# Merging one probability tile of each last-block unit by an accumulating DMA instead of summing it on TensorE

### Which function is being tuned?

```python
xn = _layernorm(x)                                   # x: (1, 2048, 512)
q = (xn @ Wq).reshape(b, t, KV, G, D)                # KV = 4, G = 4, D = 32
k, v = (xn @ Wk).reshape(b, t, KV, D), (xn @ Wv).reshape(b, t, KV, D)
scores = einsum('bqhgd,bkhd->bhgqk', q, k) / sqrt(D)
w = softmax(where(causal_mask, scores, -inf))        # the sums of its rows are what the change is about
s = einsum('bhgqk,bkhd->bqhgd', w, v).reshape(b, t, H * D) @ Wo
g = silu(xn @ W.T + b + top-2-gated low-rank update of 8 experts)
out = x + s * g
```

### What was edited?

Step i = 8 of the units with j = 3 is no longer reduced on TensorE; VectorE adds it. In the same units step i = 4 is left out of VectorE's additions: GpSimd issues a DMA that adds its probability buffer onto that of step i = 3, once the exponentials of 4 are made and the values product of 3 is done. Step 3 (the receiver) is then added by VectorE not in its place but behind step 10. So VectorE makes 11 additions in such a unit as before, now in the order 0+12, 1, 2, 5, 6, 7, 8, 9, 10, 3, 11 instead of 0+12, 1, 2, 3, 4, 5, 6, 7, 9, 10, 11 (step 12 is the first masked one). The buffers of 3 and 4 are held for longer, there are seven probability buffers instead of six, given out by when they come free, and three stacks of queries instead of four, each loaded once the scores of three units before are done. The second buffer of the output stage, `x_re1`, now lies over probability buffers and is loaded once the attention is done.

```diff
--- before.py
+++ after.py
@@ -135,9 +135,9 @@
 
 
         sbk = ExitStack()
-        NP_SLOT = 6
+        NP_SLOT, NQ = 7, 3
         k_stack = [sb(f"k_stack{s}", [KROWS, T], F32R, sbk) for s in range(2)]
-        q_stack = [sb(f"q_stack{j}", [KROWS, G, TB], F32R, sbk) for j in range(NB)]
+        q_stack = [sb(f"q_stack{n}", [KROWS, G, TB], F32R, sbk) for n in range(NQ)]
         prob = [sb(f"prob{s}", [P, G, TB], F32, sbk) for s in range(NP_SLOT)]
         acc = [sb(f"acc{s}", [P, G, TB], F32, sbk) for s in range(2)]
         sumT = sb("sumT", [P, TB // D, D], F32, sbk)
@@ -151,8 +151,9 @@
         sbk.close()
 
         sc = ExitStack()
-        x_re = [sb(f"x_re{s}", [P, TT, E], F32, sc) for s in range(2)]
+        x_re = [sb("x_re0", [P, TT, E], F32, sc)]
         y_s = [[sb(f"y_s{s}{n}", [P, KV, TB], F32R, sc) for n in "hl"] for s in range(2)]
+        x_re.append(sb("x_re1", [P, TT, E], F32, sc))
         o_st = [sb(f"o_st{s}", [P, E], F32, sc) for s in range(4)]
         sc.close()
 
@@ -168,7 +169,7 @@
             "norm_chain norm_made bound_chain flag_made "
             "range_loaded range_scored range_link causal_made range_reduced shift_made shift_stored "
             "k_loaded0 k_loaded1 v_ready "
-            "scored exp_done mask_done pv_done added sum_done sums_taken rec_made rec_spread y_made stacks_made "
+            "scored exp_done mask_done pv_done added merged sum_done sums_taken rec_made rec_spread y_made stacks_made "
             "yh_ready yl_ready s_done s_gated o_made"
         ).split():
             S[name] = sem(name)
@@ -188,7 +189,7 @@
             return [0, d, 1, d + 1, 2, d + 2, d + 3] + full[3:]
 
         BATCH = 2
-        EXTRA = (8,)
+        MERGED = {NB - 1: (3, 4, 10)}
         steps = [(h, j, i) for h in range(KV) for j in range(NB) for i in order(j)]
         NS = len(steps)
 
@@ -211,7 +212,7 @@
         def sum_on_pe(k):
 
             _, j, i = steps[k]
-            return diag(k) >= (1 if j else TT - 1) or (j == NB - 1 and i in EXTRA)
+            return diag(k) >= (1 if j else TT - 1) 
 
         def first_on_pe(k):
 
@@ -229,7 +230,7 @@
 
         def held(k):
 
-            return prob[round_of[k] % NP_SLOT], (0 if diag(k) == TT - 1 else first_q(k))
+            return prob[slot_of[round_of[k]]], (0 if diag(k) == TT - 1 else first_q(k))
 
 
         events = []
@@ -255,17 +256,45 @@
                 return to.rearrange("p (g t) -> p g t", g=g1 - g0)
             return to.rearrange("p (g t) -> p g t", g=1)[:, :, first_q(k):TB]
 
-        masks, adds, mm, aa = [], [], 0, 0
+        masks, mm = [], 0
         for k in range(NS):
             mm += diag(k) >= 0
-            aa += (not sum_on_pe(k)) and (steps[k][2] > 0 or steps[k][1] == 0)
             masks.append(mm)
 
-            adds.append(aa + (steps[k][2] == 0))
-
-        def summed_before(k):
-
-            return [n for n in range(k) if unit(n) == unit(k) and not sum_on_pe(n)]
+        def receiver(k):
+            return steps[k][1] in MERGED and steps[k][2] == MERGED[steps[k][1]][0]
+
+        def merged(k):
+            return steps[k][1] in MERGED and steps[k][2] == MERGED[steps[k][1]][1]
+
+        def step_of(u, i):
+            return steps.index((u // NB, u % NB, i))
+
+        merges = [(step_of(u, MERGED[u % NB][0]), step_of(u, MERGED[u % NB][1]))
+                  for u in range(KV * NB) if u % NB in MERGED]
+        merge_no = {k: n for n, ab in enumerate(merges) for k in ab}
+
+
+        add_order = []
+        for u in range(KV * NB):
+            own = [k for k in range(NS) if unit(k) == u and not sum_on_pe(k) and not merged(k) and not receiver(k)]
+            if u % NB in MERGED:
+                a, _, behind = MERGED[u % NB]
+                own.insert(own.index(step_of(u, behind)) + 1, step_of(u, a))
+            add_order.append(own)
+        adds, aa = {}, 0
+        for own in add_order:
+            for n, k in enumerate(own):
+                aa += n > 0 or steps[k][1] == 0
+                adds[k] = aa + (n == 0)
+
+
+        free_at, slot_of, held_before = [0] * NP_SLOT, [], []
+        for m, ks in enumerate(rounds):
+            s = min(range(NP_SLOT), key=lambda n: free_at[n])
+            held_before.append(max([n for n in range(m) if slot_of[n] == s], default=None))
+            slot_of.append(s)
+            free_at[s] = m + (9 if receiver(ks[0]) else 8 if merged(ks[0]) else 4)
 
         range_steps = [(j, i) for j in range(NB) for i in range(TT * (j + 1))]
         NR = len(range_steps)
@@ -359,24 +388,27 @@
                 sp.wait_ge(S["scored"], events_to(steps.index((h, j, order(j)[-1]))))
 
             for h in range(KV):
-                if h >= 2:
-                    scored_to(h - 2, NB - 1)
-                for row, part in enumerate((0, 1, 0)):
-                    sp.dma_start(k_stack[h % 2][row * D:(row + 1) * D, :].bitcast(F32), k_scr[part, h]
-                                 ).then_inc(k_loaded[h % 2], 16)
                 for j in range(NB):
-                    if h:
-                        scored_to(h - 1, j)
+                    n = h * NB + j
+                    if n >= NQ:
+                        scored_to((n - NQ) // NB, (n - NQ) % NB)
+                    if j == 0:
+                        for row, part in enumerate((0, 1, 0)):
+                            sp.dma_start(k_stack[h % 2][row * D:(row + 1) * D, :].bitcast(F32), k_scr[part, h]
+                                         ).then_inc(k_loaded[h % 2], 16)
                     for row, part in enumerate((0, 0, 1)):
-                        sp.dma_start(q_stack[j][row * D:(row + 1) * D, :, :].bitcast(F32),
+                        sp.dma_start(q_stack[n % NQ][row * D:(row + 1) * D, :, :].bitcast(F32),
                                      q_scr[part, h, :, :, j * TB:(j + 1) * TB]
                                      .rearrange("g d t -> d g t")).then_inc(q_loaded[j], 16)
-                    sp.dma_start(q_stack[j][SUM_ROWS:KROWS, :, :].bitcast(F32), shift_scr[j, h]
+                    sp.dma_start(q_stack[n % NQ][SUM_ROWS:KROWS, :, :].bitcast(F32), shift_scr[j, h]
                                  ).then_inc(q_loaded[j], 16)
 
 
             sp.wait_ge(S["scored"], NEV)
             for j in range(2):
+                if j:
+                    sp.wait_ge(S["pv_done"], N_ROUNDS)
+                    sp.wait_ge(S["added"], max(adds.values()))
                 sp.dma_start(x_re[j][:, :, :], x_t[j]).then_inc(xre_loaded[j], 16)
             for t in range(NT):
                 sp.wait_ge(S["o_made"], t + 1)
@@ -462,6 +494,13 @@
                     pool.affine_select(out=p, in_=p, compare_op=ALU.is_ge, fill=0.0, base=0,
                                        pattern=[[0, G], [1, P]], channel_multiplier=-1
                                        ).then_inc(S["mask_done"], 1)
+                if merged(k):
+
+                    to = merges[merge_no[k]][0]
+                    pool.wait_ge(S["exp_done"], events_to(k))
+                    pool.wait_ge(S["pv_done"], round_of[to] + 1)
+                    pool.dma_start(held(to)[0][:, :, :], held(k)[0][:, :, :], accum_op=ALU.add,
+                                   max_dma_last_dim=4 * G * TB).then_inc(S["merged"], 16)
 
 
             for j in range(NB):
@@ -533,13 +572,15 @@
             stage_a(NB - 1, False, True)
 
             for e, (m, k, g0, g1) in enumerate(events):
-                if m >= NP_SLOT and e == first_event[m]:
-
-
-                    act.wait_ge(S["pv_done"], m - NP_SLOT + 1)
-                    freed = [n for n in rounds[m - NP_SLOT] if not sum_on_pe(n)]
-                    if freed:
-                        act.wait_ge(S["added"], adds[freed[-1]])
+                if held_before[m] is not None and e == first_event[m]:
+
+
+                    act.wait_ge(S["pv_done"], held_before[m] + 1)
+                    for n in rounds[held_before[m]]:
+                        if merged(n):
+                            act.wait_ge(S["merged"], 16 * merge_no[n] + 16)
+                        elif not sum_on_pe(n):
+                            act.wait_ge(S["added"], adds[n])
                 p, c0 = held(k)
                 act.wait_ge(S["scored"], e + 1)
                 a(p[:, g0:g1, c0:c0 + TB - first_q(k)], score_out(e), ACT.Exp, scale=SCALE
@@ -684,7 +725,7 @@
                     pe.wait_ge(S["f_taken"], (NB - 1) * TT + e - 1)
                 if e >= NRING:
                     pe.wait_ge(S["exp_done"], e - NRING + 1)
-                last = mm_(score_out(e), k_stack[h % 2][:, i * P:(i + 1) * P], q_stack[j][:, g0:g1, first_q(k):TB],
+                last = mm_(score_out(e), k_stack[h % 2][:, i * P:(i + 1) * P], q_stack[unit(k) % NQ][:, g0:g1, first_q(k):TB],
                            start=True, stop=True)
                 last.then_inc(S["scored"], 1)
 
@@ -716,7 +757,7 @@
             def end_sums(k):
 
                 u = unit(k)
-                pe.wait_ge(S["added"], adds[k])
```

(27 more changed lines are left out.)

### Where does the old version spend its time?

One profiled execution on the slowest core, in us unless ns is written; L12 is line 12 of the kernel. 1 busy time (PEld: TensorE's weight loads), 2 busy tenths in 40 slices (PEclk: granted clock), 3 DMA queues, 4 the chain that ended last, 5 costly groups with the idle time before them and its releaser, 6 DMA issues.

```text
span 540.5 us, 8730 instructions
## 1 busy us (share of the span) xinstructions
PE 512.6 (95%) x3324; PEld 315.7 (58%) x3324; DVE 382.3 (71%) x448; ACT 345.1 (64%) x694; POOL 118.2 (22%) x103
## 2 busy tenths in 40 slices
PE   6998999999995999999999999999999999998997
PEld 5787888888873445454444444444444444546885
DVE  6476374464241879898878897978997888997554
ACT  4432342423304889898789798789798888895220
POOL 2560000000022322301320302330302330308440
PEclk9799999999997999999999999999999999998999
DMA  7870320501429621007212008203001000012552
GB/s 229 325 301 4 117 79 0 187 7 51 144 57 220 154 49 37 25 0 160 55 27 54 7 2 179 60 1 61 1 18 44 1 1 1 1 66 111 176 175 97
DMA packets 23578, 44.38 MB, mean 82 GB/s; under 512 B 2768, under 2 KB 3792, under 8 KB 23120
## 3 DMA queue, kind: packets, MB, share of 16 engines
q1 hardware_dynamic: 23536, 43.82, 28.3%
HBM read 28.87 MB, written 14.94 MB: 81 GB/s over the span
## 4 chain that ended last, share of the span: by engine, by line
PE 85%; DVE 6%; DMA 2%; issue 2%; ACT 2%; SPq 1%; POOL 0%; DVEq 0%; POOLq 0%; ACTq 0%
PE banks L687 27%; PE banks L711 22%; PE banks L602 11%; PE banks L744 9%; PE banks L619 8%; PE banks L708 4%; PE banks L721 3%; PE banks L572 2%; DVE acc L965 1%; ACT prob L545 1%; DMA g_all<-in_wq 1%; DMA q_stack<-shift_scr 1%; DVE sumT L973 1%; PE banks L588 1%; DVE meanvar L794 1%
## 5 line engine op out<-in xcount | busy, mean ns | idle before, releaser
L545 ACT ACTIVATE prob<-banks 128x512 f32<-128x512 f32 (+1 forms) x560 | 274.8, 616 | 54.0 <-PE banks L687 52.1
L965 DVE TENSOR_TENSOR acc<-acc,prob 128x2048 f32<-128x2048 f32 (+1 forms) x84 | 198.2, 2359 | 14.1 <-ACT prob L545 5.6
L687 PE MATMUL banks<-q_stack,k_stack 98*128 98x512 f32 (+1 forms) x560 | 154.9, 415 | 7.5 <-DMA q_stack<-shift_scr 7.4
L687 PEld LDWEIGHTS banks<-q_stack,k_stack 98*128 98x128 f32 x560 | 100.5, 190 | 93.1 <-ACT prob L545 56.4
L711 PE MATMUL banks<-prob,v_all 128*32 128x512 f32 (+3 forms) x1280 | 137.1, 533 | 7.4 <-DVE sumT L973 7.4
L462 POOL TENSOR_SCALAR_AFFINE_SELECT prob<-prob 128x512 f32<-128x512 f32 x64 | 70.7, 1116 | 237.3 <-ACT prob L545 237.3
L711 PEld LDWEIGHTS banks<-prob,v_all 128*32 128x32 f32 x1280 | 35.1, 109 | 64.1 <-issue 31.4
L965 DVE TENSOR_TENSOR acc<-prob 128x2048 f32<-128x2048 f32 (+1 forms) x16 | 34.4, 2148 | 1.0 <-POOL prob L462 1.0
L973 DVE STREAM_TRANSPOSE sumT<-banks 128x512 f32<-128x512 f32 x16 | 11.5, 717 | 32.1 <-PE banks L721 32.1
L708 PE MATMUL banks<-prob,ones 128*32 128x128 f32 (+3 forms) x352 | 28.4, 394 | 0.0
L619 PE MATMUL banks<-wT_h,xT_h 128*128 128x512 f32 x64 | 25.8, 403 | 0.0
(11 more groups left out here) (137 smaller groups left out, 593.4 us busy)
## 6 DMA issues: line engine op xcount, KB each, us to landing
q_stack<-q_scr SPq DMA_DIRECT2D x48, 256.0 KB
x_re<-in_x SPq DMA_DIRECT2D x4, 1024.0 KB, 6.2
out<-o_st SPq DMA_DIRECT2D x16, 256.0 KB, 2.0
x_all<-in_x SPq DMA_DIRECT2D x3, 1024.0 KB, 16.5
k_stack<-k_scr SPq DMA_DIRECT2D x12, 256.0 KB, 7.0
x_all<-in_x SPq DMA_DIRECT2D x4, 256.0 KB, 3.4
g_all<-in_wq SPq DMA_DIRECT2D x1, 1024.0 KB, 7.5
g_all<-in_wT SPq DMA_DIRECT2D x1, 1024.0 KB, 14.0
```

The costliest lines, as they stand in the source:

```text
L545: a(p[:, g0:g1, c0:c0 + TB - first_q(k)], score_out(e), ACT.Exp, scale=SCALE).then_inc(S["exp_done"], 1)
L687: last = mm_(score_out(e), k_stack[h % 2][:, i * P:(i + 1) * P], q_stack[j][:, g0:g1, first_q(k):TB], start=True, stop=True)
L965: v.tensor_tensor(to[:, :, q0:TB], before[:, :, q0:TB], p[:, :, c0:c0 + TB - q0], ALU.add).then_inc(S["added"], 1)
```

### What were the times without the change?

| what | value |
|---|---|
| median of 3 runs | 541.67 us (540.48 to 542.41) |
| profiled execution | 542.18 us, span 540.5 us |
| TensorE matmul busy | 512.6 us (95%) |
| VectorE busy | 382.3 us (71%) |
| ScalarE busy | 345.1 us (64%) |
| GpSimd busy | 118.2 us (22%) |
| mean granted TensorE clock | 0.984 |
| chain that ended last | PE 85%, DVE 6%, DMA 2%, issue 2%, ACT 2% |
| additions into `acc` (L965), 100 | 2.36 us mean of the 84 onto `acc`, 2.15 us of the 16 that start a unit |

### What was predicted before the run?

VectorE was taken to have the least room at the end of a head's last unit; late sums of 3 x 2.35 + 3.1 = 10 us gave a forecast of 551.5 us, between 546 and 557.

### Faster or slower?

New time over old: 1.039, so slower.

The changed kernel takes 563.03 us (558.77 to 563.63) against 541.08 us of the kernel before beside it: 1.039 times the time, 95% interval 1.033 to 1.045, 22 us slower. The forecast was 551.5 us, between 546 and 557.

The account below looks back on a forecast made before the run.

Parts of the forecast that it names:

- VectorE's idle time: In each last unit, VectorE has nothing to add after 0+12, 1 and 2 until step 5 is made: 4 us idle.
- The delay of the sums: At a last unit's end, TensorE takes VectorE's sums at 252.8 us, 2.35 us later than before; counted three times.
- The last head: In the last head, the final three additions already take 8.06 us, making the delay about 3.1 us there.
- The clock: Behind TensorE's wait for the sums: the prediction named no clock change, only a delay that stays.
- The sum: Over the four last units: 3 x 2.35 + 3.1 = 10 us slower.
- What was taken to be free: Merging DMA, some 14 us from step 4 to its use, lands in time; the query loads are early enough.
- The rival of a gain: VectorE's additions run closer to the exponentials, sums ready for TensorE: 3.5 us all gained, 538.2 us; chance of faster 0.08.

### Why was the prediction wrong in size and right in direction?

The main cause of the 22 us is one wait with a second bill. In each last unit VectorE idles 4.2 us, because the additions of steps 3 and 4, 2.36 us each, were taken out where it had next to no backlog; it hands over the sums late, TensorE stands idle for them, and its granted clock then falls from 2.4 to 1.2 GHz for the 5 us behind the wait. Filling the wait with useless products kept the clock up and gave 552.83 us against 563.03: so about 10 us are the clock, and the remaining 12 us (552.83 against 540.76 of the kernel before) are the late sums.

- **VectorE's idle time: right.** The prediction said that VectorE would be through with its first three additions, find nothing until step 5 was made, idle for 4 us and end the unit's additions late. Measured: 4.24 us idle, and the last addition 3.92 us later from the start of the unit than before (31.49 against 27.57 us). Adding steps 3, 4 and 8 all on VectorE, without the DMA, ended 1.66 us earlier than the merge did, with one addition more; that shows that it is the hole and not the load. Eleven additions in one unit are the same 27 us in both kernels; a merge that frees an early slot of an engine that waits for its producer anyway frees nothing.
- **The delay of the sums: undersized.** It was put at 2.35 us for each of three heads; it was 2.93 us (31.55 against 28.62 us from the unit's first addition). The prediction took VectorE to make the eight additions from step 5 on in 18.9 us without a gap; they took 19.46 us (231.88 to 251.34). VectorE waited another 0.23 us for step 6, and its last addition took 2.53 us instead of 2.29, beside GpSimd's two masks of the next unit. Before, the first of these masks had started as the last addition ended (249.33 and 249.39 us).
- **The last head: undersized.** 3.1 us were forecast (the terms named for it, 2.35 us and last additions of 8.06 us where the other heads have 7.08, make 3.3), and 4.77 us came (33.37 against 28.60 us). VectorE's last three additions took 8.85 us, 0.8 us more than before, beside GpSimd's work for the output stage, and 0.46 us of idle time stands ahead of them, which the sum left out though the kernel before has 0.48 us there too. In this head TensorE waited for VectorE in the kernel before already (2.06 us), so all of VectorE's lateness counts; in the other heads the sums had started 1.05 us after VectorE's end (249.39 and 250.44 us), and this room took up a part.
- **The clock: missing altogether.** This is the step that failed. The prediction priced TensorE's wait as a plain delay that "stays", and put a change in the rows behind it at nothing without a reason: it took them at the durations of the kernel before, where in the first three heads no wait for the additions stands in front of them. After 3.5 us without a product the eight sums took 1.94 us instead of 1.04, and the seven scores behind them 3.35 us instead of 1.89. From VectorE's transpose of one unit's sums to the next, the unit behind took 9.23 to 9.48 us, against 7.51 with the wait filled. Together that is 2.6 to 2.9 us for each of three heads, and about 2 us for the last head with the output stage: 10 us. The trace of the kernel before held a warning, in the last head: behind the wait of 2.06 us there, products of the output stage took 0.63 us, where the later ones take 0.39 us; the granted clock was 0.53 (490 to 493.6 us).
- **The sum.** 3 x 2.93 us and 4.8 us of late sums are 13.6 us; the kernel with the filled wait lost 12.1 us. Its filling also spares the output stage the slow start which the profiled run of the kernel before had: nine products took 3.75 us there from start to start and 2.20 us here, which accounts for the 1.5 us between the two figures. The remaining 10.2 us (563.03 against 552.83) went with the clock.
- **What was taken to be free: right in what was named.** The merging DMA landed 7.1 us after its issue, well within the 14 us that it had, and no addition waited for it; with step 8 back on TensorE and the same DMAs the loss was 8.8 us, not 22, and these 8.8 us hold that kernel's late sums and the last head's slow clock. With only the seven buffers, three query stacks and the later load left of the change, the kernel took 540.79 us against 540.76 (ratio 1.0004, interval 0.9982 to 1.0026).
- **The rival of a gain: refuted.** It held that VectorE might end close enough to the exponentials for all of 3.5 us to be gained. ScalarE did lose its gap behind step 8, but the wait for the sums stood in its stead: ScalarE idles 6.14 us at that point.

The Trainium skill describes the fall of the clock in "TensorE: Matmul & The Clock Gate", section "HAM oscillation — how this bites in real kernels": a wait in the midst of a loop lets the clock gate close, so that the work behind it starts at half rate, and this is paid again at each pass. This case's traces agree: 1.00 ahead of the wait and 0.50 behind it, in each of the four last units.

What stays open: which waits bring the clock down. Behind three waits of 1.5 us (the merge kept, step 8 back on TensorE) it stayed at 1.00, and behind every unfilled wait of 3.5 us or more it fell. Near 2 us it went both ways. With step 8 on VectorE and nothing merged it stayed up behind 1.92 us in the first head and fell behind 2.03 and 1.91 us in the second and the third. In the last head it fell behind 2.06 us in the kernel before, and stayed at 1.00 behind 2.04 us with only the buffers, the stacks and the later load changed (488.7 to 492.4 us). The runs don't tell these apart. Nor was a version tried in which VectorE's hole is filled with other additions, so that the merge frees real time on it.

### What carries over to other kernels?

Taking work off an engine helps only if the engine has a backlog at that point: where it already waits for its producer, an operation left out early becomes idle time, and one moved to the end becomes lateness. Look for the place where the engine ends last in the stage, and take the work from there.

A new wait of TensorE may have to be paid twice: as the wait itself, and as a stretch at half clock behind it, with the rows behind it at the durations that they show at 1.2 GHz. Here the second bill came behind every unfilled wait of 3.5 us or more, behind some near 2 us, and behind none of the three of 1.5 us. In the changed kernel it was almost as large as the first (10 and 12 us); products that nobody uses, put into the wait, made it go away.

### What did the runs show of the hardware that was not expected?

GpSimd's masks take 0.63 us each when VectorE is not adding, and 5.25 us for two beside its additions, as this timeline of GpSimd in the kernel after shows (the first row stands while VectorE waits for sums, the last one beside the unit's last additions):

```profile
216.03 0.63 POOL L494 TENSOR_SCALAR_AFFINE_SELECT prob<-prob 128x512 f32<-128x512 f32 x1 [12.43 <-ACT prob L586]
...
246.58 5.25 POOL L494 TENSOR_SCALAR_AFFINE_SELECT prob<-prob 128x512 f32<-128x512 f32 x2 [13.01 <-ACT prob L586]
```

The Trainium skill, "SBUF — State Buffer", section "SBUF: two separate sides", has VectorE and GpSimd share one pair of ports, which is locked for the whole instruction by whichever starts first: an operation of VectorE with two inputs in SBUF, or a GpSimd operation that reads there. The trace fits this: a mask beside additions of 2.3 us takes about 2.6 us. No run tests whether the ports are the cause. What the runs do show is the price of the meeting on both sides: in the changed kernel VectorE ends late enough for the next unit's masks to stand beside its last addition, which took 2.53 us instead of 2.29.
